# Splits of x on VectorE alone, turned rows moved by ScalarE, and one tile normalised ahead, in a four-layer graph kernel

### Which function is being tuned?

```python
# layer 0 (16 heads), and layer 3 in the same helper (8 heads)
seq = (x @ W_seq).reshape(N, H, DH)
scores = leaky_relu(score1[:, :, None] + score2[:, None, :]); attn = softmax(masked by adj)
hidden = einsum('hij,jhd->ihd', attn, seq).reshape(N, D_IN) @ W_out + b_out
x = x + elu(hidden)                       # called x1 below
h = relu(layernorm(x1))
# layer 1 (nucleus), twice over
A = nucleus_softmax((Xa @ W1) @ W2 @ (Xa @ W3).T)
Xf = R @ Xf; Xa = A @ Xa; Z = Z + Xf @ U1 + Xa @ U2
x = x1 + layernorm(h + Z) * gamma + beta
# layer 2: dot-product attention on adj; layer 3: graph attention and a four-matrix MLP
```

### Which lines change?

There are five edits. In the front of both graph-attention layers ScalarE normalises three tiles before the loop and then tile t + 3, where it was t + 2. In the mixing stage ScalarE copies the turned hidden rows, VectorE makes both subtractions of all 16 splits (each lower part two tiles behind), and GpSimd makes none. The keys of quarters 2 and 3 are both made after the last turned tile. x1 is no longer stored by SyncE's queue: 16 copies of beta are put into its memory during layer 0, and in the mixing stage GpSimd issues DMAs that add each tile of x1 to it. So x1 + beta is read back in layer 1, and GpSimd's additions of beta there, with the load of its row, are gone.

```diff
@@ -395,10 +395,11 @@
             root(0)
             normalise(0)
             normalise(1)
+            normalise(2)
             root(1)
             for t in range(T):
-                if t + 2 < T:
-                    normalise(t + 2)
+                if t + 3 < T:
+                    normalise(t + 3)
                 if t % TC == 3 and t // TC + 2 < QUARTERS:
                     root(t // TC + 2)
                 if t == T - 2:
@@ -715,15 +716,18 @@
 class MixInputs:
 
 
-    def __init__(self, core, m, sems, w_dram, b_dram, w1t_dram, w2_dram, w3_dram):
+    def __init__(self, core, m, sems, w_dram, b_dram, w1t_dram, w2_dram, w3_dram, x1_dram, beta_dram, begun):
         self.w_in, self.fold_in = sems
         self.W = core.take(KD * D, m.big_c + 8 * D).rearrange("p (k d) -> p k d", k=KD)
         self.b = core.take(D)
         self.W1T, self.W2 = core.take(D, m.w + 2 * BANK + 2 * T), core.take(W2N)
         self.W3 = core.take(KD * W2N, m.w + 3072).rearrange("p (k a) -> p k a", k=KD)
         self.drams = (w_dram, b_dram, w1t_dram, w2_dram, w3_dram)
+        self.x1_dram, self.beta_dram, self.begun = x1_dram, beta_dram, begun
 
     def load(self, sp):
+        for t in range(T):
+            sp.dma_start(self.x1_dram[t, :, :], self.beta_dram).then_inc(self.begun, 16)
         w_dram, b_dram, w1t_dram, w2_dram, w3_dram = self.drams
         sp.dma_start(self.W[:, :, :], w_dram).then_inc(self.w_in, 16)
         sp.dma_start(self.b[:, :], b_dram).then_inc(self.w_in, 16)
...
@@ -785,10 +787,7 @@
                 sp.dma_start(X[:, spans[c], :], x_dram[spans[c], :, :].rearrange("t p d -> p t d")).then_inc(x_in[c], 16)
             folds.load(sp)
             core.clear_past(sp)
-            for t in range(T):
-                sp.wait_ge(x_ready, t + 1)
-                sp.dma_start(x1_dram[t, :, :], X[:, t]).then_inc(x_stored, 16)
-            sp.wait_ge(x_stored, 16 * T)
+            sp.wait_ge(m.x1_stored, 16 * T)
 
         @block.tensor
         def _(pe):
@@ -842,27 +841,26 @@
                     turn_normal(t - TURN)
                 if t == KEYS:
                     pe.wait_ge(fold_moved, 1)
-                if t >= KEYS and (t - KEYS) % TC == TC - 1:
+                if t >= KEYS and (t - KEYS) % TC == TC - 1 and t < T:
                     keys((t - KEYS) // TC)
+            for c in (QUARTERS - 2, QUARTERS - 1):
+                keys(c)
 
         @block.gpsimd
         def _(pool):
-            for t in range(T - ON_VECTOR):
-                pool.wait_ge(n_ready, t + 1)
-                if t >= 2:
-                    pool.wait_ge(low_ready, t - 1)
-                nc.gpsimd.tensor_tensor(rest[:, t % 2], XA[:, t], upper_half(XA[:, t]), ALU.subtract).then_inc(rest_ready, 1)
-                pool.wait_ge(mid_ready, t + 1)
-                nc.gpsimd.tensor_tensor(XS[:, t, 1], rest[:, t % 2], XS[:, t, 0], ALU.subtract).then_inc(low_ready, 1)
+            def add_x(t):
+                pool.wait_ge(x_ready, t + 1)
+                pool.dma_start(x1_dram[t, :, :], X[:, t], accum_op=ALU.add).then_inc(m.x1_stored, 16)
+
+            pool.wait_ge(ins.begun, 16 * T)
+            for t in range(T):
+                add_x(t)
 
         @block.scalar
         def _(act):
             def middle_part(n):
-                if n < T - ON_VECTOR:
-                    act.wait_ge(rest_ready, n + 1)
-                else:
-                    act.wait_ge(last_rest, n + 1 - (T - ON_VECTOR))
-                nc.scalar.activation(XS[:, n, 0], rest_of(n), ACT.Copy).then_inc(mid_ready, 1)
+                act.wait_ge(rest_ready, n + 1)
+                nc.scalar.activation(XS[:, n, 0], rest[:, n % 2], ACT.Copy).then_inc(mid_ready, 1)
 
             def move_keys(c):
                 act.wait_ge(kq_done, c + 1)
@@ -884,6 +882,15 @@
                 nc.scalar.activation(XA[:, n], X[:, n], ACT.Relu, bias=m.nmr[:, n:n + 1], scale=m.rstd[:, n:n + 1]) \
                     .then_inc(n_ready, 1)
 
+            def move_hidden(t):
+                act.wait_ge(t_done, t + 1)
+                if t >= 2:
+                    act.wait_ge(mm_done, t - 1)
+                nc.scalar.activation(hT[:, t % 2], core.bank(t % 2).rearrange("p (k n) -> p k n", k=KD), ACT.Copy) \
+                    .then_inc(ht_ready, 1)
+
+            move_hidden(0)
+            move_hidden(1)
             for t in range(T):
                 exp_of_lower(t)
                 if t and t % TC == 0:
@@ -891,31 +898,27 @@
                 n = t - (TURN - 1)
                 if n >= 0:
                     normalise(n)
-                if n >= 1:
-                    middle_part(n - 1)
+                if n >= 2:
+                    middle_part(n - 2)
+                if t + 2 < T:
+                    move_hidden(t + 2)
                 if t == 3 * TC:
                     move_keys(0)
             normalise(T - TURN + 1)
-            middle_part(T - TURN)
+            middle_part(T - TURN - 1)
             move_keys(1)
             root(QUARTERS - 1)
             for n in range(T - TC, T):
                 normalise(n)
-            for n in range(T - TURN + 1, T):
+            for n in range(T - TURN, T):
                 middle_part(n)
                 if n == T - TC:
-                    move_keys(2)
+                    move_keys(QUARTERS - 2)
             move_keys(QUARTERS - 1)
 
         @block.vector
         def _(dve):
             own = Chain(dve, own_done)
-
-            def move_hidden(t):
-                dve.wait_ge(t_done, t + 1)
-                if t >= 2:
-                    dve.wait_ge(mm_done, t - 1)
-                nc.vector.tensor_copy(hT[:, t % 2], core.bank(t % 2).rearrange("p (k n) -> p k n", k=KD)).then_inc(ht_ready, 1)
 
             def bias(t):
                 dve.wait_ge(mm_done, t + 1)
@@ -948,15 +951,12 @@
 
             def low(n):
                 dve.wait_ge(mid_ready, n + 1)
-                own(nc.vector.tensor_tensor(XS[:, n, 1], rest_of(n), XS[:, n, 0], ALU.subtract))
-
-            move_hidden(0)
+                own(nc.vector.tensor_tensor(XS[:, n, 1], rest[:, n % 2], XS[:, n, 0], ALU.subtract))
+
             dve.wait_ge(folded, 1)
             nc.vector.tensor_copy(W12[:, :, :], core.bank(6)[:, 0:KD * A].rearrange("p (k a) -> p k a", k=KD)) \
                 .then_inc(fold_moved, 1)
             for t in range(T + TURN):
-                if t + 1 < T:
-                    move_hidden(t + 1)
                 if t < T:
                     bias(t)
                 if 1 <= t <= T:
@@ -968,11 +968,11 @@
                     scales(t // TC - 1)
                 if 0 <= t - TURN < T:
                     move_normal(t - TURN)
-                if t - TURN >= T - ON_VECTOR:
-                    n = t - TURN
-                    if n - 2 >= T - ON_VECTOR:
-                        low(n - 2)
-                    nc.vector.tensor_tensor(rest_of(n), XA[:, n], upper_half(XA[:, n]), ALU.subtract).then_inc(last_rest, 1)
+                n = t - TURN
+                if n >= 2:
+                    low(n - 2)
+                if n >= 0:
+                    nc.vector.tensor_tensor(rest[:, n % 2], XA[:, n], upper_half(XA[:, n]), ALU.subtract).then_inc(rest_ready, 1)
             low(T - 2)
             low(T - 1)
     return XA, XS, KQ, W3, W12
...
@@ -1084,13 +1083,6 @@
         span = slice(c * self.TC, (c + 1) * self.TC)
         sp.dma_start(self.Y[:, span, :], self.y_dram[span, :, :].rearrange("t p d -> p t d")).then_inc(self.y_in[c], 16)
 
-    def bias_on_gpsimd(self, pool, c):
-        if c == 0:
-            pool.wait_ge(self.g_in, 32)
-        pool.wait_ge(self.x_in[c], 16)
-        for t in range(c * self.TC, (c + 1) * self.TC):
-            self.nc.gpsimd.tensor_tensor(self.x1(t), self.x1(t), self.beta[:, :], ALU.add).then_inc(self.biased, 1)
-
     def vector(self, dve):
 
 
@@ -1112,10 +1104,10 @@
 
         def output(t):
             if t == 0:
-                dve.wait_ge(self.g_in, 32)
+                dve.wait_ge(self.g_in, 16)
             dve.wait_ge(self.n1_ready, t + 1)
             own(nc.vector.tensor_tensor(self.n2[:, :], self.n1[:, t % 4], self.gamma[:, :], ALU.mult))
-            dve.wait_ge(self.biased, t + 1)
+            dve.wait_ge(self.x_in[t // self.TC], 16)
             nc.vector.tensor_tensor(self.Y[:, t], self.n2[:, :], self.x1(t), ALU.add).then_inc(self.out_ready, 1)
             dve.wait_ge(self.out_ready, t + 1)
             own(nc.vector.bn_stats(self.st2[:, :], self.Y[:, t]))
...
@@ -1424,11 +1416,7 @@
                 pool.wait_ge(adj_in[g // T], g % T * 16 + 16)
                 nc.gpsimd.tensor_tensor(adj[:, g % T], adj[:, g % T], m.ident[:, :], ALU.add).then_inc(adj_ready, 1)
             add_z(2 * T - 3)
-            front.bias_on_gpsimd(pool, 0)
             add_z(2 * T - 2)
-            pool.wait_ge(front.var2_ready, 4)
-            for c in range(1, QUARTERS):
-                front.bias_on_gpsimd(pool, c)
             add_z(2 * T - 1)
 
         @block.tensor
...
```

(35 more changed lines are left out.)

### What did one profiled run look like?

One profiled execution on the slowest core, in us unless ns is written; L12 is line 12 of the kernel. 1 busy time (PEld: TensorE's weight loads), 2 busy tenths in 40 slices (PEclk: granted clock), 3 DMA queues, 4 the chain that ended last, 5 costly groups with the idle time before them and its releaser, 6 DMA issues. The chain is left out here.

```text
span 3470.6 us, 39018 instructions
## 1 busy us (share of the span) xinstructions
PE 3160.1 (91%) x14520; PEld 1313.4 (38%) x14520; DVE 2636.1 (76%) x3660; ACT 2122.2 (61%) x2261; POOL 545.8 (16%) x300
## 2 busy tenths in 40 slices
PE   6899999987799999896999999999999998899988
PEld 2322222243344444442444444444444443222223
DVE  4599999887999999959999999761333333388884
ACT  1577777657899999638999998231111112477762
POOL 1076766530000000000000000110000000111100
PEclk9999999998899999997999999999999999999999
DMA  6100000123222222231111111310111105000101
GB/s 163 37 27 36 24 36 24 60 93 77 51 31 31 31 34 31 31 132 44 31 31 31 31 31 31 106 52 37 46 53 41 46 34 103 26 25 24 67 25 49
DMA packets 120083, 165.79 MB, mean 48 GB/s; under 512 B 38456, under 2 KB 72120, under 8 KB 114808
## 3 DMA queue, kind: packets, MB, share of 16 engines
q1 hardware_dynamic: 77712, 130.52, 10.8%
q0 software_dynamic: 42240, 33.56, 6.8%
HBM read 154.16 MB, written 35.06 MB: 55 GB/s over the span
## 5 line engine op out<-in xcount | busy, mean ns | idle before, releaser
L217 PE MATMUL banks<-arena 128*128 128x512 f32 (+4 forms) x2480 | 911.8, 520 | 44.9 <-ACT arena L2047 11.0
L690 PE MATMUL banks<-arena 128*32 128x512 f32 x7168 | 812.7, 600 | 53.8 <-DVE arena L561 45.1
L1677 DVE SCALAR_TENSOR_TENSOR arena<-arena 128x2048 bf16<-128x2048 f32 x272 | 641.9, 2360 | 1.1
L217 PEld LDWEIGHTS banks<-arena 128*128 128x128 f32 (+3 forms) x2480 | 399.1, 176 | 507.3 <-issue 466.2
L1801 ACT ACTIVATE arena<-arena 128x2048 uint8<-128x2048 f32 x240 | 480.6, 2003 | 113.1 <-DVE arena L1695 74.5
L1806 ACT ACTIVATE arena<-arena 128x2048 int8<-128x2048 f32 x240 | 479.1, 1996 | 0.0
L1511 PE MATMUL banks<-arena 128*128 128x512 f32 x1024 | 448.3, 596 | 21.7 <-ACT arena L1821 21.7
L425 ACT ACTIVATE banks<-arena 128x1024 f32<-128x1024 f32 x330 | 369.1, 1119 | 123.8 <-DVE arena L561 120.2
L690 PEld LDWEIGHTS banks<-arena 128*32 128x32 f32 x7168 | 207.3, 110 | 624.4 <-issue 387.7
L1462 PE MATMUL banks<-arena 128*128 128x512 bf16 (+1 forms) x1280 | 421.2, 476 | 0.0
L561 DVE SCALAR_TENSOR_TENSOR arena<-banks,arena 128x1024 f32<-128x1024 f32 x330 | 388.0, 1217 | 12.7 <-PE banks L690 0.7
(11 more groups left out here) (181 smaller groups left out, 2727.2 us busy)
## 6 DMA issues: line engine op xcount, KB each, us to landing
arena<-adjT POOLq DMA_DIRECT2D x48, 512.0 KB, 14.2
arena<-c SPq DMA_DIRECT2D x24, 1024.0 KB, 4.6
arena<-adjT SPq DMA_DIRECT2D x16, 1024.0 KB, 6.5
arena<-adj SPq DMA_DIRECT2D x16, 1024.0 KB, 5.1
arena<-x SPq DMA_DIRECT2D x12, 1024.0 KB, 9.7
x<-arena SPq DMA_DIRECT2D x32, 256.0 KB, 2.0
y<-arena POOLq DMA_DIRECT2D x32, 256.0 KB, 4.0
arena<-L_U SPq DMA_DIRECT2D x4, 1024.0 KB, 9.4
```

The source lines that it names most:

```text
L217: last = nc.tensor.matmul(out, lhsT, rhs, start=(n == 0), stop=(n == len(pairs) - 1))
L690: last = nc.tensor.matmul(sums(par, b)[i * Q:(i + 1) * Q, :], Vs[:, par, jt, b * Q:(b + 1) * Q], tile_[:, i * BANK:(i + 1) * BANK], start= ...
L1677: return own.put(nc.vector.scalar_tensor_tensor(masked[:, :], Es[u][:, :], tables[u][:, PLUS, h:h + 1], Es[u][:, :], ALU.is_gt, ALU.mult, ...
```

### How long did it take before?

| what | value |
|---|---|
| median of three runs | 3463.24 us |
| profiled execution, its time | 3472.36 us |
| profiled execution, its span | 3470.6 us |
| mean granted TensorE clock | 0.97 |
| TensorE matmuls busy | 3160.1 us (91%) |
| VectorE busy | 2636.1 us (76%) |
| ScalarE busy | 2122.2 us (61%) |
| GpSimd busy | 545.8 us (16%) |
| front of layer 0, to the first head product | about 0 to 131 us |
| mixing stage | about 686 to 795 us |
| second half of the nucleus stage's end, into layer 2's front | about 2208 to 2350 us |
| front of layer 3 | about 2896 to 3000 us |

### What did the forecast say?

The prediction took the kernel as bound by TensorE over most of its span. Its terms were 24 us off for the fronts, 1 us added for the mixing stage and 3 us off at layer 1's end: 3463 - 24 + 1 - 3 = 3437 us, range 3427 to 3448.

### Did it help?

New time over old: 0.9909, so faster.

The changed kernel takes 3433.84 us (median of four runs, 3433.15 to 3438.8) against 3463.44 us before (3462.8 to 3469.1): 29.6 us less, a ratio of 0.9909 with a 95% interval of 0.9894 to 0.9923 (the two medians alone give 0.9915, inside it). The profiled executions stand further apart, 3470.6 us before and 3431.4 us after, because the one profiled before was one of the longer ones; over 25 further runs the kernel before took 3461.48 to 3472.75 us, with a median of 3468.52 us.

What follows compares the result with a forecast made beforehand.

Steps and rivals of the forecast that it cites:

- The fronts: Both graph-attention fronts: with one tile normalised ahead, nearly all TensorE waits for ScalarE go, 11.8 + 12 = about 24 us.
- The wait that was counted as worth nothing: Fronts: waits before the first scores, about 2 us in layer 3, not counted, as a VectorE chain holds those scores anyway.
- The mixing stage: Mixing stage: VectorE loses the copy, gains 13 pairs of splits, its updates are no longer stretched; taken as 1 us slower.
- the tail: End of mixing stage: pays something back, as splits precede the last scales and 3.5 us of keys follow the last turn.
- VectorE's relief: Mixing stage: VectorE's sum falls by about 2 us and stays close to TensorE's.
- VectorE's updates of x: Mixing stage: GpSimd's subtractions no longer stretch the two updates, 1029 and 917 ns against 0.69 us: 9 us.
- The end of layer 1: Nucleus stage's handover: beta additions no longer stretch VectorE's small operations, for which TensorE stood 6.5 us: about 3 us less.
- The other side: Mixing stage: VectorE without slack and ScalarE's move in the loop lose 2 us a tile, 32 us: 3468 us; slower 0.03.

### Why was the prediction right?

**The outcome.** 3437 us was forecast, in a range of 3427 to 3448 us; 3433.84 us was measured. The main cause of the gain is one edit of three lines in the front of the two graph-attention layers: with it alone, the kernel before took 3437.77 us beside 3468.52 us, a ratio of 0.9913, where the whole change has 0.9909. All the rest of the change, without that edit, gave 0.9985. The forecast took off 26 us and 29.6 us were measured. The kernel before was itself measured at 3463.44 us and, in 25 later runs, at 3468.52 us, and against the latter the gain is 34.7 us. So the gain was forecast too small by 3.6 to 8.7 us, while the time lies inside the range either way.

**The fronts, forecast 24 us: the mechanism was right, the term was too small.** The step was that TensorE stands while ScalarE first moves the projected values and only then normalises the next tile, and that a tile made ahead takes these waits away. In the traces they vanish. The fronts shrink from 117.9 to 103.7 us and from 110.1 to 95.0 us, 29.3 us in all; with the edit alone it is 13.2 + 13.5 = 26.7 us. The forecast summed the waits, nine in each loop, of which seven are 1.39 us, to 11.8 and 12 us. A tile really went from 5.48 to 3.87 us, 1.61 us less, since a turn whose input is ready also starts before the product ahead has ended. From the first to the last turn behind the first scores, the loop went from 64.5 to 51.1 us in layer 0 and from 64.4 to 51.0 us in layer 3, 13.4 us in each, so the term should have been 26.8 us. The other 2.5 us of the fronts lie outside the loops, and no forecast was made of them. At least a part is chance: a kernel with the old front had a front of layer 3 of 108.5 us, 1.6 us less than before, with its loop at 64.4 us. The Trainium skill, page "Perfetto Trace Analysis", section "Identifying Performance Opportunities", has one look for the gaps of the engine that should be saturated and make what they wait for start sooner, and adds that a gap that repeats can mean too few buffers for the next tile. The first half agrees with this trace; as to the second, the two buffers of the normalised tiles are the same two before and after, and it is the order of ScalarE's instructions that differs.

**The wait that was counted as worth nothing: right.** About 2 us of layer 3's waits, and in layer 0 the longest one, 4.8 us, were left out of the sum since VectorE's statistics and weights hold the first scores anyway. With that one wait taken away and the loop left alone, the wait for VectorE grew from 4.2 to 9.2 us, and the front became 0.7 us shorter.

**The mixing stage, forecast 1 us slower: the tail was right, the steady part was not in the sum, and the sign depends on the clock.** In the changed kernel the stage was 3.7 us shorter; with the same edits of it but the old front it was 0.8 us longer in one kernel (110.4 against 109.6 us) and 2.0 us shorter in another (107.6 us). That VectorE's updates of x would no longer be stretched was right: they fell from 1029 and 917 ns to 682 and 692 ns, 16 x (0.347 + 0.225) = 9.2 us, where 9 us was forecast. That the tail pays something back was right too: from the last bias to the first logits it took 26.4 us before, and 28.9 us with the changed order and about as much of it at the lower clock, 2.5 us more, an estimate from one pair of traces. In the changed kernel it took 27.7 us, as less of it ran at the lower clock. The step that failed is that VectorE's relief was given no gain of its own: the steady part, from the sixth to the last bias, fell from 54.8 to 53.1 us, 1.7 us. Handing only the copy of the turned rows to ScalarE gave 52.9 us, and making only the splits on VectorE 55.1 us. So it is the relief by the copy that shortens this part, and the move of the splits is nearly neutral. The other 3.2 us of the changed kernel lie ahead of the first bias, where TensorE ran at its full clock. The forecast did not foresee it, and as far as the traces show it was luck: it came about as well with the old front when only the copy was moved, and not in the two kernels that had the stage's edits with the old front. The times of the kernels with the mixing edits, the splits or the copy alone could not be told from the kernel before by their runs, so this rests on the traces.

**The end of layer 1, forecast 3 us: the size was right, and the clock added to it.** The stage fell from 161.1 to 157.0 us, 4.1 us, with GpSimd's additions of beta gone, and stayed at 161.1 us in the kernel that changed the mixing stage alone. Three operations of VectorE ahead of TensorE's longest wait took 0.62, 0.94 and 1.46 us beside GpSimd and 0.16, 0.16 and 0.69 us without it, and that wait fell by the same 2.0 us. The product behind it took 5.37 us at the lower clock before and 3.67 us after. In the kernel with the tile ahead alone, which has the long wait and a product of 3.67 us, the stage took 159.7 us, so 2.7 us are left at like clock. Why the product ran at the lower clock in five of the six kernels with the long wait is not shown; with the short wait it did not in either of the two.

**The other side, forecast as 3468 us if the mixing stage lost 2 us a tile:** it did not come about. In the changed kernel's trace no product of the mixing stage waited for ScalarE's move of the turned rows, and the steady part of the stage lost nothing but gained 1.7 us.

**What stays open.** With the tile ahead alone, the heads of layer 0 were 2.3 us shorter and the mixing stage 1.7 us, though neither was edited. Both stages begin with stretches of TensorE at its lower clock, and these were shorter in that profile: over the first 75 us of the heads the granted clock was 0.93, against 0.86 before. The fuller front is not needed for it. Of the kernels with the old front, the one with only the copy moved had 0.93 and heads of 552.3 us, and one had 0.91 and 552.7 us, against 554.0 to 554.3 us in others. Whether the fuller front makes it more likely was not tried.

### What carries over to other kernels?

Where one engine serves two steps of a pipeline in a fixed order, look at its order. It may stand waiting for a result of the slow engine while the step that makes the slow engine's next input is queued behind that wait. Issuing that step one turn of the loop earlier costs no work, and here gave 27 us in the fronts with the same two buffers. Before summing such waits, ask for each which other chain ends just behind it, and measure the period of the loop on either side: the row of a wait can be smaller than what leaving it out is worth. And before a microsecond or two of a stage is put down to an edit, see whether TensorE ran at the same clock in both traces.

### What did the runs show of the hardware?

**GpSimd stretches some of VectorE's instructions and not others.** In the mixing stage before, VectorE's `scalar_tensor_tensor` with two inputs in SBUF took 1029 ns on average beside GpSimd's subtractions (single ones took from 0.68 to 1.54 us) and 682 ns without. These rows of the same stretch before are of operations with an input in PSUM or with a single input:

```profile
L933 DVE BATCH_NORM_STATS2 arena<-arena 128x6 f32<-128x512 f32 x16 | 11.1, 694 | 0.6
L924 DVE TENSOR_TENSOR arena<-banks,arena 128x512 f32<-128x512 f32 x16 | 11.0, 688 | 12.3 <-PE banks L217 12.2
L946 DVE COPY arena<-banks 128x512 f32<-128x512 f32 x16 | 11.0, 687 | 7.2 <-PE banks L814 7.0
```

They took 695, 689 and 687 ns after. The Trainium skill, page "GPSIMD Engine Reference", section "8. Key points", says that GpSimd shares its SBUF interfaces with VectorE and contends with instructions in a 2-port mode or with two SBUF inputs; these rows agree. At the end of layer 1 two operations of VectorE on 128x1 took 0.62 and 0.94 us in place of 0.16 us beside GpSimd's additions, so the 0.46 and 0.78 us added to these small operations are much like the 0.4 to 0.9 us added to those of 128x512. Not each one is hit: a multiplication of VectorE with two SBUF inputs took 0.68 us there, just ahead of the addition that took 1.46 us.

**The clock at the start of a stage is worth microseconds.** Windows before: the start of the heads of layer 0, and of the mixing stage (stretch, length, busy us of TensorE, of its weight loads, VectorE, ScalarE and GpSimd, then the granted clock, the DMA share and GB/s).

```profile
125.00:200.00 75.00, 63.56 (x684) 20.43 (x684) 60.41 (x40) 51.63 (x36) 22.51 (x12) 0.86 0.09 36
686.00:700.00 14.00, 14.00 (x43) 8.02 (x42) 4.46 (x8) 1.99 (x4) 0.00 (x0) 0.77 0.94 346
```

The same stretches of the changed kernel:

```profile
111.00:186.00 75.00, 61.76 (x702) 20.56 (x708) 62.90 (x42) 53.08 (x36) 23.18 (x13) 0.93 0.09 33
669.00:683.00 14.00, 13.88 (x53) 7.79 (x54) 4.28 (x8) 4.57 (x8) 0.90 (x1) 1.00 0.94 327
```

The mixing stage reaches its first bias after 9.0 us before and after 5.8 us here, and its first product of eight matmuls takes 5.27 and 3.70 us. But the kernel with the copy alone handed to ScalarE, with the old front, also took 5.8 us, so this is not a fixed effect of the change. Whole executions differ in the same way: of 25 runs of the kernel before, the two shortest, 3461.48 and 3461.53 us, had a mean granted clock of 0.974, and the two longest, 3472.59 and 3472.75 us, had 0.970. The two levels of the clock are 1.2 and 2.4 GHz, 0.5 and 1.0 in these columns.
